# A graph layer's source rows: seven columns gathered by GpSimd and one selected by TensorE, in place of eight gathered

## The edit

GpSimd gathers seven of a chunk's eight columns. The eighth comes from a table in SBUF: partition p of it holds the 98 node rows 98p to 98p+97, as 7 groups of 14 rows, in two f32r halves (the rounded value and the remainder). For each of the column's 128 edges the host passes the source index (two layouts, `sel_rows` and `sel_cols`); on the chip it is split into a key (index / 14, rounded down) and an offset from 0 to 13. The keys, spread to all partitions by a DMA for four chunks at a time, are compared with each partition's seven key numbers, for two chunks in two instructions, which gives seven one-hots of 128 x 128 for each chunk. TensorE sums 14 products (7 groups x 2 halves) of 128 x 128 by 128 x 448 into one bank; VectorE multiplies by the offset's one-hot, and sums over the 14 offsets into column 7 of the slot. The selection of chunk v+1 stands on TensorE between the transposes of chunk v and the second layer of v-1. `loc_ring`, `keep_ring` and the new `key_ring` lie in the space of `dst_rows`, which is free once the staging is over, and the compare values of `end_hot` are read by a broadcast of 64 instead of eight copies.

```diff
+GK = COLS - 1
+SA = 14
+SG = 7
+PAIR = 2
+ROUND = 1.5 * 2 ** 23
...
+        table = [sb(f"table{n}", [P, SG, SN], F32R) for n in range(2)]
+        key_hot = sb("key_hot", [P, 2, SG, PAIR * P], F32R)
...
+        shared = dst_rows[:].rearrange("p b e -> p (b e)")
+        LOCS, KEEPS = RING * ANY // 2, RING * P
+        loc_ring = shared[:, 0:LOCS].bitcast(BF16).rearrange("p (r e) -> p r e", e=ANY)
+        keep_ring = shared[:, LOCS:LOCS + KEEPS].bitcast(BF16).rearrange("p (r n) -> p r n", n=2 * P)
+        key_ring = shared[:, LOCS + KEEPS:LOCS + 2 * KEEPS].bitcast(F32).rearrange("p (r e) -> p r e", e=P)
...
-        iota_view = ps_iota[:].rearrange("p (k n) -> p k n", n=WIN)
+        ps_place = ps_iota[:, 0:WIN]
+        iota_view = ps_place.unsqueeze(1).broadcast_to([P, COLS, WIN])
+        key_place = ps_iota[:, WIN:WIN + SG]
...
-        TURN = 16 * COLS
+        TURN = 16 * GK
...
+            def load_key(s, half):
+                sp.dma_start(key_ring[:, FOUR * half:FOUR * half + FOUR, :].rearrange("p c e -> p (c e)"),
+                             key_dram[bass.ds(s, FOUR), :].rearrange("c e -> (c e)").unsqueeze(0)
+                             .broadcast_to([P, FOUR * P])).then_inc(s_key[half], 16)
...
@@ GpSimd
-                for k in range(COLS):
+                for k in range(GK):
                     nc.gpsimd.indirect_dma_start(
                         feat[:, slot, k, 0:D], None, h_dram,
...
@@ TensorE
-                pe.wait_ge(s_gather[slot], turn * (16 * COLS) + 16 * COLS)
+                pe.wait_ge(s_gather[slot], turn * TURN + TURN)
+                pe.wait_ge(S["sel_ready"], i * RING + v + 1)
...
+            def select(i, v):
+                first = v - v % PAIR
+                pe.wait_ge(S["hots_made"], i * RING + first + PAIR)
+                for g in range(SG):
+                    for half in range(2):
+                        mm = pe.matmul(ps_sel, key_hot[:, v // PAIR % 2, g, P * (v % PAIR):P * (v % PAIR) + P],
+                                       table[half][:, g, :], start=(g == 0 and half == 0),
+                                       stop=(g == SG - 1 and half == 1))
+                mm.then_inc(S["sel_sum"], 1)
...
+                turn_features(i, v)
+                select(i, v + 1)
                 if later(i, v):
-                    turn_features(i, v)
                     second_layer(i, v - 1)
...
@@ ScalarE, VectorE: the table, once
+            nc.scalar.copy(table[0][:].rearrange("p g (f a) -> p g a f", f=D),
+                           h_even.rearrange("p (g a) f -> p g a f", a=SA)).then_inc(S["table_ready"], 1)
...
+                    nc.vector.tensor_tensor(table[1][:].rearrange("p g (f a) -> p g a f", f=D),
+                                            h_even.rearrange("p (g a) f -> p g a f", a=SA),
+                                            table[0][:].bitcast(F32).rearrange("p g (f a) -> p g a f", f=D),
+                                            ALU.subtract).then_inc(S["table_ready"], 1)
...
@@ VectorE, in each chunk
+            def place_keys(i, first, a, z):
+                if a == 0 and first % FOUR == 0:
+                    dve.wait_ge(s_key[first // FOUR % 2], i * 16 + (first // RING * 16 + 16))
+                slot, count = first % RING, z - a
+                nc.vector.tensor_tensor(
+                    key_hot[:, first // PAIR % 2, a:z, :],
+                    key_ring[:, slot:slot + PAIR, :].rearrange("p c e -> p (c e)").unsqueeze(1)
+                    .broadcast_to([P, count, PAIR * P]),
+                    key_place[:, a:z].unsqueeze(2).broadcast_to([P, count, PAIR * P]),
+                    ALU.is_equal).then_inc(S["hots_made"], 1)
+
+            def take_selected(i, v):
+                dve.wait_ge(S["sel_sum"], i * RING + v + 1)
+                nc.vector.scalar_tensor_tensor(
+                    out=sel_tmp[:].rearrange("p (f a) -> p f a", a=SA),
+                    in0=off_place[:].unsqueeze(1).broadcast_to([P, D, SA]),
+                    scalar=offset[:, bass.ds(i * RING + v, 1)],
+                    in1=ps_sel.rearrange("p (f a) -> p f a", a=SA),
+                    op0=ALU.is_equal, op1=ALU.mult).then_inc(S["sel_step"], 1)
+                dve.wait_ge(S["sel_step"], i * RING + v + 1)
+                nc.vector.tensor_reduce(feat[:, v % RING, GK, 0:D], sel_tmp[:].rearrange("p (f a) -> p f a", a=SA),
+                                        AX.X, ALU.add).then_inc(S["sel_ready"], 1)
...
                     split_ends(i, v - 2)
+                if v % 2:
+                    place_keys(i, v + 3, 0, FOUR)
+                else:
+                    place_keys(i, v + 2, FOUR, SG)
+                take_selected(i, v + 1)
+                if later(i, v - 1):
                     keep_best(i, v - 2)
...
+    picked = np.stack([np.asarray(src)[a:a + CE].reshape(2, P, Q)[1, :, Q - 1] for a in padded])
+    given["sel_rows"], given["sel_cols"] = picked, picked.T

```

More of the change, by code:

```diff
@@ L26, with gnn_layer @@
 EPS = 1e-5
-def gnn_layer(nc, x, src, dst, edge_attr, W1, b1, W2, b2, src_cols, dst_first, attr_cols, out):
+def gnn_layer(nc, x, src, dst, edge_attr, W1, b1, W2, b2, src_cols, dst_first, attr_cols, sel_rows, sel_cols, out):
     N, D = x.shape
@@ L53, in gnn_layer @@
     REST = N - FULLP * T
-    assert FULLP < P
+    assert FULLP < P and T == SA * SG
+    CPAD = sel_rows.shape[0]
+    SN = SA * D
     h_dram = nc.dram_tensor("h_rows", (N, D), F32, kind="Internal").ap()
@@ L62, in gnn_layer @@
     keep_dram = nc.dram_tensor("keep_rows", (Q, C, 2 * P), BF16, kind="Internal").ap()
+    key_dram = nc.dram_tensor("key_rows", (CPAD, P), F32, kind="Internal").ap()
     end_dram = nc.dram_tensor("end_rows", (C, CE), BF16, kind="Internal").ap()
@@ L87, in gnn_layer @@
         idx = sb("idx", [P, 2 * RING, COLS], I32)
-        loc_ring = sb("loc_ring", [P, RING, ANY], BF16)
-        keep_ring = sb("keep_ring", [P, RING, 2 * P], BF16)
         end_ring = sb("end_ring", [P, RING, COLS], BF16)
         term_ring = sb("term_ring", [P, RING, P])
+        table = [sb(f"table{n}", [P, SG, SN], F32R) for n in range(2)]
+        key_hot = sb("key_hot", [P, 2, SG, PAIR * P], F32R)
+        key_stage = sb("key_stage", [P, NB, P])
+        key_src = sb("key_src", [P, NB, P], I32)
+        off_src = sb("off_src", [P, CPAD], I32)
+        off_key = sb("off_key", [P, CPAD])
+        offset = sb("offset", [P, CPAD])
+        sel_tmp = sb("sel_tmp", [P, SN])
+        key_i = sb("key_i", [P, SG], I32)
+        off_i = sb("off_i", [P, SA], I32)
+        off_place = sb("off_place", [P, SA])
         edge_hot = sb("edge_hot", [P, 2, 2, 2 * P])
@@ L151, in gnn_layer @@
         ps_pick = ps_picked[:, 0:Q * WIN]
-        ps_flag = ps_spare[:, 0:P]
+        ps_flag = ps_turned[:, 2 * P:3 * P]
+        ps_sel = ps_spare[:, 0:SN]
         ps_made = [ps_biased, ps_spare]
-        iota_view = ps_iota[:].rearrange("p (k n) -> p k n", n=WIN)
+        ps_place = ps_iota[:, 0:WIN]
+        iota_view = ps_place.unsqueeze(1).broadcast_to([P, COLS, WIN])
+        key_place = ps_iota[:, WIN:WIN + SG]
         fin_bank = [ps_feat[:], ps_hid[:], ps_val[:], ps_spare[:]]
@@ L165, in gnn_layer @@
             fin_turned fin_max fin_step out_ready out_done
+            key_pad key_in key_step key_made key_out off_step table_ready hots_made sel_sum sel_step sel_ready
             any_in any_gather_begun any_turned any_t_ready any_hid_sum any_hid_ready
@@ L171, in gnn_layer @@
         s_idx = [sem(f"idx_in{n}") for n in range(2)]
+        s_key = [sem(f"key_in{n}") for n in range(2)]
         s_aux = [sem(f"aux_in{n}") for n in range(2)]
@@ L301, in _ @@
                                  dst[LAST:E].rearrange("(r e) -> r e", r=1)).then_inc(S["dst_in"], 16)
+            full = CPAD // P
+            sp.wait_ge(S["key_pad"], 1)
+            sp.dma_start(key_src[:, 0:full, :], sel_rows[0:full * P, :].rearrange("(b r) e -> r b e", r=P)
+                         ).then_inc(S["key_in"], 16)
+            sp.dma_start(key_src[0:CPAD - full * P, full, :], sel_rows[full * P:CPAD, :]).then_inc(S["key_in"], 16)
+            sp.dma_start(off_src[:], sel_cols).then_inc(S["key_in"], 16)
             sp.dma_start(firsts[:], dst_first).then_inc(S["firsts_in"], 16)
@@ L311, in _ @@
             load_idx(RING * COLS, 1)
+            sp.wait_ge(S["key_made"], 1)
+            sp.dma_start(key_dram[0:full * P, :].rearrange("(b r) e -> r b e", r=P), key_stage[:, 0:full, :]
+                         ).then_inc(S["key_out"], 16)
+            sp.dma_start(key_dram[full * P:CPAD, :], key_stage[0:CPAD - full * P, full, :]).then_inc(S["key_out"], 16)
             for b in range(NB):
@@ L339, in _ @@
             sp.wait_ge(S["term_stored"], 16 * (1 + len(h_parts)))
+            sp.wait_ge(S["check_step"], 2)
+            sp.wait_ge(S["key_out"], 32)
+            for n in range(2):
+                load_key(FOUR * n, n)
             load_aux(0, 0, FOUR)
             load_aux(FOUR, 1, FOUR)
```

(54 more changed lines are left out.)

## The program it belongs to

```python
def gnn(x, edge_index, edge_attr, W1, b1, W2, b2):
    rol, col = edge_index                       # source and destination of 412,500 edges, sorted by destination
    e_feat = concatenate([x[rol], x[col], edge_attr], axis=-1)     # 32 + 32 + 32
    h = relu(e_feat @ W1 + b1)                  # 64
    v = h @ W2 + b2                             # 32
    x_cand = segment_max(v, col, num_segments=12500)
    return maximum(x_cand, x)

h = maximum(layernorm(x), 0.0)                  # 12,500 x 32, float32
x = x + gnn(h, stack([src, dst]), edge_attr_32, W1, b1, W2, b2)
```

## Where the time went without the edit

| | before |
|---|---|
| time, median of 3 (lowest to highest) | 4127.72 us (4126.92 to 4127.73) |
| profiled execution: time, span | 4127.09 us, 4125.2 us |
| GpSimd busy | 3077.5 us, 75% |
| TensorE matmuls busy | 2308.1 us, 56% |
| TensorE weight loads busy | 1170.8 us, 28% |
| VectorE busy | 1342.7 us, 33% |
| ScalarE busy | 953.1 us, 23% |
| mean granted TensorE clock | 0.74 of full speed |
| DMA queues' share of 16 engines (indirect, SyncE's and ScalarE's) | 14.7%, 10.2% and 4.5% |

### Its profile

How to read it: one execution, slowest core, us unless ns; L and a number is a source line. 1 busy time by engine, 2 the same in 40 slices (tenths; PEclk the granted TensorE clock), 3 DMA queues, 4 the chain that set the end, 5 groups by cost and what they waited for, 6 DMA issues and landing times.

```text
span 4125.2 us, 34275 instructions
## 1 busy us (share of the span) xinstructions
PE 2308.1 (56%) x7428; PEld 1170.8 (28%) x7428; DVE 1342.7 (33%) x3353; ACT 953.1 (23%) x1853; POOL 3077.5 (75%) x3253
## 2 busy tenths in 40 slices
PE   2455555555556555655555565565555556555555
PEld 1222232222223222322322232232222223222223
DVE  6333333323333233333333233332333333233334
ACT  3222222222222222222222222222222222222221
POOL 6677777777777777777777777777777777777775
PEclk9777777767677777677777777777777777777777
DMA  7333222232322223232222223222222322223222
GB/s 188 67 60 59 54 55 52 52 54 52 56 50 55 52 52 54 51 57 51 55 52 52 55 52 57 50 54 52 52 55 52 57 50 54 53 51 56 51 50 32
DMA packets 317490, 232.90 MB, mean 56 GB/s; under 512 B 142857, under 2 KB 264703, under 8 KB 317476
## 3 DMA queue, kind: packets, MB, share of 16 engines
q0 software_dynamic: 103680, 53.11, 14.7%
q1 hardware_dynamic: 184708, 126.81, 10.2%
q10 hardware_dynamic: 29088, 52.83, 4.5%
HBM read 220.39 MB, written 12.13 MB: 56 GB/s over the span
## 4 chain that ended last, share of the span: by engine, by line
POOL 66%; issue 22%; DMA 4%; SPq 3%; DVE 2%; PE 2%; POOLq 0%; ACT 0%; DVEq 0%
POOL feat L409 66%; DMA feat<-h_rows,idx 4%; SPq L278 1%; PE ps_feat L467 1%; DMA end_ring<-end_rows 1%; DVE keep_stage L773 0%; SPq L277 0%; SPq L238 0%; PE ps_picked L518 0%; POOLq L406 0%; DVE feat L914 0%; PE ps_spare L478 0%; PE ps_val L498 0%; DVE running L815 0%; SPq L280 0%
## 5 line engine op out<-in xcount | busy, mean ns | idle before, releaser
L409 POOL DMA_INDIRECT feat<-h_rows,idx x3224 | 3060.8, 949 | 1009.6 <-issue 970.3
L467 PE MATMUL ps_feat<-ident,feat 128*128 128x128 f32 x1612 | 376.9, 377 | 1456.4 <-DMA feat<-h_rows,idx 1456.4
L848 DVE TENSOR_TENSOR best<-ps_picked,best 32x64 f32 x1612 | 356.2, 221 | 2263.4 <-PE ps_picked L518 2247.3
L467 PEld LDWEIGHTS ps_feat<-ident,feat 128*128 128x128 f32 x1612 | 243.8, 187 | 1544.4 <-DMA feat<-h_rows,idx 1542.9
L488 PE MATMUL ps_hid<-feat_t,w_blk 128*128 128x512 f32 x806 | 630.6, 878 | 9.3 <-ACT feat_t L645 9.3
L645 ACT COPY feat_t<-ps_feat 128x512 f32<-128x512 f32 x403 | 236.0, 586 | 1606.4 <-PE ps_feat L467 1604.3
L635 ACT ACTIVATE hidden<-ps_hid,b_col 128x512 f32<-128x512 f32 x403 | 276.9, 687 | 1104.7 <-PE ps_hid L490 1104.7
L490 PE MATMUL ps_hid<-edge_hot,term_ring 128*128 128x512 f32 x806 | 492.6, 698 | 35.5 <-DVE edge_hot L823 35.5
L518 PE MATMUL ps_picked<-end_hot,ends 128*128 128x256 f32 x1612 | 444.4, 420 | 1.6 <-DVE ends L836 0.9
L518 PEld LDWEIGHTS ps_picked<-end_hot,ends 128*128 128x128 f32 x1612 | 334.4, 289 | 263.2 <-issue 246.0
L498 PE MATMUL ps_val<-hidden,w_blk 128*64 128x256 f32 x1612 | 396.7, 586 | 0.7 <-ACT hidden L635 0.6
(11 more groups left out here) (93 smaller groups left out, 342.1 us busy)
## 6 DMA issues: line engine op xcount, KB each, us to landing
feat<-h_rows,idx POOLq DMA_INDIRECT x3224, 2.4
attr_ring<-attr_cols_in ACTq DMA_DIRECT2D x201, 256.0 KB, 3.0
loc_ring<-loc_rows SPq DMA_DIRECT2D x100, 512.0 KB
term_ring<-term_rows SPq DMA_DIRECT2D x404, 64.0 KB
keep_ring<-keep_rows SPq DMA_DIRECT2D x100, 256.0 KB
term_rows<-best SPq DMA_DIRECT2D x3, 1792.0 KB
idx<-src_cols_in SPq DMA_DIRECT2D x51, 32.0 KB
end_ring<-end_rows SPq DMA_DIRECT2D x100, 8.0 KB
```

Of the source, the lines that this page charges most:

```text
L409: nc.gpsimd.indirect_dma_start(feat[:, slot, k, 0:D], None, h_dram, bass.IndirectOffsetOnAxis(ap=idx[:, v % (2 * RING), k:k + 1].bitcast(U ...
L467: mm = pe.transpose(ps_feat[:, to:to + P], feat[:, slot, 2 * c:2 * c + 2, :].rearrange("p a k -> p (a k)"), ident[:])
L848: mm = nc.vector.tensor_tensor(col, ps_pick[D * q:D * q + D, WIN * q:WIN * q + WIN], col, ALU.max)
```

## Measured

The edit cost 5.2% of the run time.

The changed kernel takes 4344.81 us (median of 8, 4327.34 to 4352.3) against 4127.72 us: ratio 1.0521, 95% interval 1.0503 to 1.054. It is slower, by 217 us, and lies outside the range of 3610 to 3890 us.

The account below looks back on a forecast made before the run. The prediction took GpSimd's gathers to bound the kernel, narrowly still after the change: 4128 - 504 = 3624 us, with some half-clock chunks and a longer tail likely 3655 us, range 3610 to 3890 us.

Parts of the forecast that it names:

- the step that set 8.5 us of TensorE per chunk against 8.75 us of gathers: TensorE per chunk: 7.7 us of work plus about 0.8 us waiting for the scan, against 7 x 1.25 us of gathers.
- The gather term: GpSimd's chain of waits: one gather of eight goes in each chunk, 403 x 1.25 = 504 us off.
- TensorE's size: The 14 added matmuls of 448 columns per chunk: about 3.5 us at full clock, 6.3 to 7.5 at half.
- VectorE's work: Per chunk, a compare (about 1.2 us) and two passes (about 1.1 us) added: 3.3 us grows to about 5.6 us.
- The clock: TensorE's granted clock, mean 0.74 before: falls after idle gaps of 3 to 7 us, which were expected to go.
- The named way to slower: TensorE's clock stays at 0.74, needs 11.2 us per chunk and becomes the bound: about 4600 us; slower overall given 0.10.

## Looking back

### Why the prediction was wrong

**The main cause, shown.** Each load of the staging rings covers four chunks, starts when TensorE has picked the ends of the chunk that last used that half of the rings, and must land before VectorE can make the next edge one-hots. Load and the two TensorE steps up to the next pick form a loop. In the changed kernel it is 25.6 + 16.2 = 41.8 us (41.4 in the mean) where seven gathers for four chunks need 35.0 us. Releasing the same load at VectorE's scan instead of TensorE's pick, with all work kept, took the time from 4344.81 to 3941.95 us; with that and three of four term blocks left out besides, it was 3663.18 us, and GpSimd bounded it again.

**What failed: the step that set 8.5 us of TensorE per chunk against 8.75 us of gathers, and from that expected GpSimd to stay the bound, at 3655 us.** The sum compared the engines' work per chunk and took the other engines' waits to be for the gathers. The wait for the load, which comes every fourth chunk in both kernels, it put at nothing, without a reason. The page before showed it: 215.2 us of VectorE idle ahead of `edge_hot` until `end_ring` landed. The gathers, at 40 us per four chunks, hid a loop of 34.3 us (24.3 of load, 10.0 of steps, measured in the kernel before with its eighth gather left out). Under seven gathers, at 35.0 us, less than 1 us of slack was left, and the change added 7.5 us.

**What the change put into the loop.** Two selections, 4.15 and 2.89 us, stand between the one-hot and the releasing pick, and behind the first of them the chain also runs through VectorE's two new passes, 1.3 us. The steps grew by 6.2 us and not by the sum of these, 8.3, since the first step's second layer and pick (1.05 and 1.17 us in the loop without the change) no longer lie in the chain. Leaving out half of the products took 304 us off (4041.3 us). The key load, ahead of the others in SyncE's queue, costs another 142 us (4202.41 us without it). VectorE's passes were not tried alone. Without any of this, the kernel before with seven gathers took 3635.64 us.

**The gather term was right.** 504 us was forecast for one gather of eight; taken away alone in the kernel before, it gave 491 us.

**TensorE's size was roughly right, its place was not.** 3.5 us was estimated for 14 products at full clock; they took 2.89 us in the chain. The step was put at 8.5 us; between two waits for a load the selections start at 2016.52 and 2024.16 us of the changed kernel's timeline, 7.6 us apart, below the 8.75 us of the gathers. The steps had room; the loop had under 1 us. VectorE's work was sized right: 5.6 us per chunk was forecast, 2270.9 us over 403 chunks are 5.6.

**The clock did what was forecast, apart from the gap at each load.** It rose from 0.74 to 0.87 in the mean and stayed at 1.00 between loads; only after each 10 us wait for a load did TensorE restart at 0.50. There the turn of the ends took 0.69 us instead of 0.44, the transposes 0.85 instead of 0.44, and the selection, within which the clock rose, 4.15 instead of 2.89. This lengthens the loop by 1.9 us, and follows from the wait. The named way to slower, a clock that stays at 0.74 and 4600 us, did not happen: the kernel came out slower by another mechanism. The Trainium skill, "TensorE: Matmul & The Clock Gate", section "Part 1: The HAM clock gate (the "warmup" mystery)", puts an idle array at 1.2 GHz and a busy one at 2.4 GHz; the windows at 0.50 and 1.00 agree.

**A second mis-sizing, in an expectation.** The issue of a 64 KB term block was read as 3.6 us of cost. With three of four blocks left out, the load was 4.4 us shorter, 1.5 us each, and the issue of the transfer behind them grew from 1.94 to 8.22 us; the kernel took 3936.23 us, where 3700 was expected. The Trainium skill, "DMA: Bandwidth & Descriptors", section "Queues, rings and completion order", says that each DMA engine takes a ring's descriptors in order; a load whose length follows what is queued ahead agrees with it, but no run tests the order by itself.

### What to carry to other kernels

Before work is moved off the bounding engine, list the loops that pass through the buffers' reuse (release, load, first use, back to the release) and add up each one: a loop that the present bound hides becomes the next bound, and work on an engine with idle time costs nearly its whole length if it stands inside (half of the products were 3.5 us of one loop, and 3.0 us of the mean loop). A wait on a load is a sign that there is such a loop, however small its sum on the page; the sum does not say whether it bounds. Ahead of the same one-hot VectorE waited 215.2 us in the kernel before, 775.2 us in it with seven gathers, where the gathers still set the time, and 899.3 us in the changed kernel, where the loop did. What tells is the loop's length, read in a stretch where the bounding engine is ahead. The release itself is worth looking at first: here the pick was a later event than the reuse needed, the scan being the rings' last reader, and naming the scan turned a kernel 5% slower than the one before into one 4.5% faster.

### What the runs showed of the hardware that was not expected

- The time on a DMA-issuing line was not that transfer's cost. Four term blocks' issue took about 14.5 us and looked like 3.6 us each; without three of them the line behind took 6.3 us more, and the load was only 4.4 us shorter.
- Bytes did not tell a transfer's share of the load. Three term blocks, 192 KB, were worth 4.4 us of one load (4.1 us of the mean loop); the key load, 256 KB, 1.4 us of the mean loop. By the profiles' counts of DMA packets the blocks are 386 packets per load (320300 less 281689, over 100) and the keys 144 (320300 less 305900, over 100): about 11 and 10 ns a packet. That packets and not bytes set it was not tried.
- A release earlier by 4.6 us (11.6 instead of 16.2 us after the one-hot) shortened the mean loop by 4.0 us; in the loop shown, the load itself took 0.8 us longer.
